# Expert stage of an attention and mixture-of-experts kernel: four loads for the first expert, VectorE alternating between normalising and finishing, one signal per finished row tile

## The chip, the core and the metric

The kernel runs on one core of a Trainium2 chip. The core has five engines with queues of their own: TensorE (PE in the rows; PEld is its weight load), VectorE (DVE), ScalarE (ACT), GpSimd (POOL) and SyncE (SP, which here only issues transfers). They meet only at semaphores: an instruction that waits holds back everything behind it on its engine. The metric is the device time of the core in microseconds (us).

## What is computed

The input x has 16 batches of 256 rows of 256 numbers, 4096 rows in all. A cross attention with 16 heads is added to x, and then a mixture of eight experts, of which each row visits one; an expert takes at most 512 rows, in order of their position.

```python
x = x + xattn(layernorm(x), ctx, ctx, mask, Wq, bq, Wk, bk, Wv, bv, Wo, bo)
# ffn of xt = layernorm(x), T = 4096 rows, E = 8 experts, C = T // E = 512 places in each
probs = softmax(xt @ wg);  idx = argmax(probs)
locations = cumsum(one_hot(idx)) - one_hot(idx)          # place of a row in its expert
mask = one_hot(idx) * (locations < C);  gate = sum(probs * mask)
exp_in  = einsum('tec,th->ech', dispatch, xt)            # rows gathered by expert and place
exp_out = einsum('ech,efh->ecf', exp_in, W) + b
x = x + einsum('tec,ecf->tf', gate * dispatch, exp_out)
```

## The kernel before

The program has two stages. The first is a pipeline over the 16 batches: normalisation, attention, residual, router. At its end GpSimd scatters every row, with its mean, its inverse deviation, its gate and its row number (260 numbers), to its place in `slots_d` in device memory; place 512*e and those after it belong to expert e. The change doesn't touch this stage.

The second stage, the expert stage, runs over the eight experts e. The 512 places of an expert are four row tiles of 128 (GT = 4), taken as two halves r of two tiles. The steps of one half are these:

- **Load** (SP): `g_rows[:, e % 6]` takes the 520 KB of a whole expert in one transfer, with the semaphore `g_landed[e]`. The first six are issued at once, when the last scatters have landed; the last two wait until the buffer is free, by `y_chain`.
- **Normalise** (VectorE, `slots_normed`, L939): one instruction for each row tile, into `g_n`, which has room for two experts; each adds one to `gn_ready`.
- **Transpose** (TensorE, `slots_T`, L1198): two transposes for each row tile, four for a half, into bank 0 or bank 1; they wait for `gn_ready`.
- **Copy** (ScalarE, L728): from the bank into `g_T`, which also has room for two experts.
- **Product** (TensorE, L1212): four fp32 products, which the trace shows as eight matmuls, into one of four banks; `y_made` counts the halves.
- **Finish** (VectorE, L954 and L960): `g_y` is the bank plus the expert's bias, for both tiles; then, for each tile, `g_out` is gate times `g_y` plus the row itself. `y_chain` counts these.
- **Scatter** (GpSimd, L574): one indirect transfer for each row tile from `g_out` to the output, 32 in all. `g_out` has room for two experts, so VectorE waits for `y_out` before it fills a room again; that wait stands at the copy of the row numbers into `g_tok` (L949).

The orders are written out by hand. TensorE transposes both halves of expert 0, and then, for each half (e, r) in turn, makes the product of (e, r) and the transposes of (e+1, r) behind it. VectorE normalises experts 0, 1 and 2 first, and then, for each expert e, finishes both halves of e and normalises expert e+3. These are the loops at L942 to L962 and L1202 to L1216.

Of the kernel before, what the change touches and what calls it, by code (L numbers as in the profile page):

```python
# [5 lines left out]
P = 128  # L6
ALU = mybir.AluOpType
# [16 lines left out]
def xattn_moe(nc, x, ctx_t, mask, wq, bq, wk, bk, wv, bv, wo, bo, wg, w_exp_t, b_exp, out):  # L24
    B, S, D = x.shape
    E = wg.shape[1]
# [15 lines left out]
    MEAN, RSTD, GATE, TOK = D, D + 1, D + 2, D + 3  # L42
    GT = CAP // P
    FARR = 4
    FARS = T // (FARR * P)
    GR = 6
# [11 lines left out]
    with ExitStack() as es:  # L58
        def sb(name, shape, dt=F32):
            return es.enter_context(nc.sbuf_tensor(name, shape, dt))  # L60

        def sem(name):
            return es.enter_context(nc.semaphore(name))
# [67 lines left out]
        g_rows = sb("g_rows", [P, GR, GT, ROW])  # L131
# [4 lines left out]
        be_sb = sb("be_sb", [P, E, D])  # L136
# [8 lines left out]
        g_out = spare[2].rearrange("p (s g n) -> p s g n", s=2, g=GT)  # L145
        g_y = sb("g_y", [P, 2, D])
# [22 lines left out]
        store_out = [sem(f"store_out{s}") for s in range(RING)]  # L169
        scat_out = [sem(f"scat_out{s}") for s in range(RING)]  # L170
        g_landed = [sem(f"g_landed{e}") for e in range(E)]
        y_out = [sem(f"y_out{s}") for s in range(2)]

        pool_const = sem("pool_const")
# [39 lines left out]
        gT_made = sem("gT_made")  # L214
        gT_ready = sem("gT_ready")
        y_made = sem("y_made")
        y_chain = sem("y_chain")
# [13 lines left out]
        def g_bank(e, r):  # L231

            return ((P2[0], P2[1]), (CB, M[0]))[e % 2][r]
# [53 lines left out]
        def _(sp):  # L287
# [104 lines left out]
            for s in range(RING):  # L392
                n = len(range(s, B, RING))
                sp.wait_ge(scat_out[s], 32 * (n + 1))
            sp.wait_ge(took["O"], B)
            slots_v = slots_d.rearrange("(e g p) c -> e p g c", e=E, p=P)
            for e in range(E):
                if e >= GR:
                    sp.wait_ge(y_chain, 4 * (e - GR + 1))
                sp.dma_start(g_rows[:, e % GR], slots_v[e]).then_inc(g_landed[e], 16)  # L400
            for s in range(2):
                sp.wait_ge(y_out[s], 16 * GT * (E // 2))
# [2 lines left out]
        def _(pool):  # L405
# [163 lines left out]
                pool.wait_ge(store_out[s], 16 * (len(range(s, B, RING)) + 1))  # L569
            for e in range(E):  # L570
                for t in range(GT):
                    if t % 2 == 0:
                        pool.wait_ge(y_chain, 4 * e + 2 * (t // 2 + 1))
                    g.indirect_dma_start(out_rows, bass.IndirectOffsetOnAxis(ap=g_tok[:, e, t:t + 1], axis=0),  # L574
                                         g_out[:, e % 2, t, :], None, bounds_check=T - 1, oob_is_err=False
                                         ).then_inc(y_out[e % 2], 16)
# [154 lines left out]
        def _(dve):  # L731
            v = nc.vector
# [198 lines left out]

            dve.wait_ge(we_landed, 16 * (1 + E // 2))

            def slots_normed(e):
                dve.wait_ge(g_landed[e], 16)
                if e >= 2:
                    dve.wait_ge(gT_made, 2 * (e - 1))
                for t in range(GT):
                    v.tensor_scalar(g_n[:, e % 2, t], g_rows[:, e % GR, t, 0:D], g_rows[:, e % GR, t, MEAN:MEAN + 1],  # L939
                                    g_rows[:, e % GR, t, RSTD:RSTD + 1], ALU.subtract, ALU.mult).then_inc(gn_ready, 1)  # L940

            slots_normed(0)  # L942
            slots_normed(1)
            for e in range(E):
                if e + 2 < E:
                    slots_normed(e + 2)
                if e >= 2:
                    dve.wait_ge(y_out[e % 2], 16 * GT * (e // 2))
                v.tensor_copy(g_tok[:, e], g_rows[:, e % GR, :, TOK])  # L949
                for r in range(2):  # L950
                    dve.wait_ge(y_made, 2 * e + r + 1)
                    if 2 * e + r:
                        dve.wait_ge(y_chain, 4 * e + 2 * r)
                    v.tensor_tensor(g_y[:, :, :], g_bank(e, r)[:, :].rearrange("p (q n) -> p q n", q=2),  # L954
                                    be_sb[:, e].rearrange("p (o n) -> p o n", o=1).to_broadcast([P, 2, D]),
                                    ALU.add).then_inc(y_chain, 1)
                    dve.wait_ge(y_chain, 4 * e + 2 * r + 1)
                    for q in range(2):
                        t = 2 * r + q
                        o = v.scalar_tensor_tensor(out=g_out[:, e % 2, t], in0=g_y[:, q], scalar=g_rows[:, e % GR, t, GATE:GATE + 1],  # L960
                                                   in1=g_rows[:, e % GR, t, 0:D], op0=ALU.mult, op1=ALU.add)
                    o.then_inc(y_chain, 1)  # L962

        @block.tensor
        def _(pe):
# [226 lines left out]
            def slots_T(e, r):  # L1192
                if e >= 1:
                    pe.wait_ge(gT_ready, 2 * (e - 1) + r + 1)
                for q in range(2):
                    pe.wait_ge(gn_ready, GT * e + 2 * r + q + 1)
                    for c in range(KC):
                        o = t_.transpose(P1[r][:, c * S + q * P:c * S + (q + 1) * P],  # L1198
                                         g_n[:, e % 2, 2 * r + q, c * P:(c + 1) * P], ident[:, :])
                o.then_inc(gT_made, 1)  # L1200
# [4 lines left out]
            for e in range(E):  # L1205
                for r in range(2):
                    pe.wait_ge(gT_ready, 2 * e + r + 1)
                    if e >= 2:
                        pe.wait_ge(y_chain, 4 * (e - 2) + 2 * r + 1)
                    for q in range(2):  # L1210
                        for c in range(KC):
                            o = t_.matmul(g_bank(e, r)[:, q * D:(q + 1) * D], g_T[:, e % 2, r, c, q * P:(q + 1) * P],  # L1212
                                          weT[:, e, c, :], start=(c == 0), stop=(c == KC - 1))
                    o.then_inc(y_made, 1)
                    if e + 1 < E:
                        slots_T(e + 1, r)  # L1216
# [39 lines left out]
```

## Time and profile before

| | us |
|---|---|
| median of three timed runs | 469.59 (469.37 to 470.34) |
| the profiled execution: own time | 470.42 |
| the profiled execution: span of its instructions | 468.7 |
| last scatter of the first stage issued at | 406.00 |
| loads of the expert stage issued from | 408.24 |
| first product / first scatter to the output / last one start at | 414.44 / 420.80 / 461.53 |

Times in the rows are counted from the start of the span. 1.72 us of the execution's own time lie outside of the span. An instruction's time runs from its start to its end, and neighbours on one engine overlap, so a group's time is shorter than the sum over its instructions. The number in square brackets at the end of a timeline row is the engine's idle time just before, with what released it; "PEclk" is the granted clock of TensorE as a share of its 2.4 GHz, so 0.50 is its lower level of 1.2 GHz. In the names, `ks` stands for `g_n`, `g_T` and `g_out` alike, which lie in that tensor's memory.

### The profile page before, as it was taken

The page shows a single profiled execution, that of the slowest core. Times are in us where ns is not written, and L with a number is a line of the kernel's source. Part 1 is how long each engine was busy: PE and PEld are TensorE (multiplying, and loading weights), DVE is VectorE, ACT ScalarE, POOL GpSimd, SP SyncE. Part 2 cuts the span into 40 slices and gives each one's busy share as a digit, 9 for nine tenths or more (in the row PEclk, how much of TensorE's full clock was granted, in tenths as well). Part 3 has the DMA queues.
Part 4 walks back from the last instruction along what each step waited for, and adds up shares of the span by engine and source line. Part 5 has one row for each costly group of instructions (what it writes and reads, how often), then busy time and mean ns, then how long its engine had stood idle before and what let it go on. Part 6 is the DMA issues. An engine that isn't in the chain of part 4 may idle for free.

```text
span 468.7 us, 12248 instructions
## 1 busy us (share of the span) xinstructions
PE 406.5 (87%) x3588; PEld 299.8 (64%) x3588; DVE 356.3 (76%) x937; ACT 280.3 (60%) x565; POOL 286.2 (61%) x487
## 2 busy tenths in 40 slices
PE   0568889999999999999999999999999995179940
PEld 0453656777677777768676777677766655168830
DVE  6318757878988898888989878989788755259860
ACT  2441767777877778687868677777777671022200
POOL 3666637565677676777767677677662543407773
PEclk9965989999999999999999999999999997569985
DMA  6577672635344453636362634445362321185221
GB/s 201 171 243 252 224 197 73 174 82 151 103 150 117 140 142 120 173 104 190 88 192 68 183 87 142 116 135 136 116 170 83 115 71 43 29 266 171 98 100 56
DMA packets 59787, 64.10 MB, mean 137 GB/s; under 512 B 6532, under 2 KB 56678, under 8 KB 59619
## 3 DMA queue, kind: packets, MB, share of 16 engines
q1 hardware_dynamic: 54690, 51.01, 38.3%
q0 software_dynamic: 4224, 12.08, 7.0%
q10 hardware_dynamic: 832, 0.53, 0.4%
q8 instruction: 19, 0.31, 0.3%
q14 instruction: 22, 0.17, 0.1%
HBM read 21.59 MB, written 16.93 MB: 82 GB/s over the span
## 4 chain that ended last, share of the span: by engine, by line
PE 76%; DVE 9%; DMA 5%; issue 4%; POOL 3%; ACT 2%; POOLq 0%; DVEq 0%; SPq 0%
PE bank L993 20%; PE bank L1040 15%; PE bank L1010 13%; PE bank L1024 12%; PE bank L984 8%; PE bank L1118 3%; DVE g_y L954 2%; DMA out<-ks,g_tok 2%; DVE ks L960 1%; DMA qs<-nm_rows 1%; POOL out L574 1%; PE bank L1212 1%; PE bank L1051 1%; DVE mx L767 1%; DVE ks L939 1%
## 5 line engine op out<-in xcount | busy, mean ns | idle before, releaser
L767 DVE TENSOR_REDUCE mx<-bank 128x2 f32<-128x512 f32 x256 | 165.7, 685 | 35.0 <-PE bank L1024 32.9
L597 ACT ACTIVATE probs<-bank 128x512 f32<-128x512 f32 x256 | 139.0, 595 | 56.3 <-PE bank L1010 54.6
L1024 PE MATMUL bank<-ks,qs 99*128 99x256 bf16 x512 | 101.3, 281 | 1.1 <-DVE mx L767 1.1
L1010 PE MATMUL bank<-qs,ks 102*128 102x256 bf16 x512 | 98.3, 275 | 1.8 <-DMA qs<-nm_rows 1.7
L1040 PE MATMUL bank<-probs,v_sb 128*32 128x256 f32 x1024 | 82.1, 393 | 0.0
L474 POOL TENSOR_TENSOR qk<-qk,parts 128x512 f32<-128x512 f32 x32 | 37.4, 1170 | 47.4 <-ACT parts L643 42.7
L1010 PEld LDWEIGHTS bank<-qs,ks 102*128 102x128 bf16 x512 | 40.9, 100 | 34.6 <-issue 22.2
L1024 PEld LDWEIGHTS bank<-ks,qs 99*128 99x128 bf16 x512 | 48.6, 99 | 18.2 <-issue 6.0
L574 POOL DMA_INDIRECT out<-ks,g_tok x32 | 32.3, 1008 | 23.3 <-DVE ks L960 14.1
L540 POOL DMA_INDIRECT slots_d<-rows,sloti x32 | 33.0, 1032 | 13.8 <-issue 7.2
L633 ACT ACTIVATE qk<-bank,bias_qk 128x256 f32<-128x256 f32 x64 | 26.9, 471 | 24.3 <-PE bank L993 24.3
L481 POOL TENSOR_TENSOR parts<-qk,parts 128x512 bf16<-128x512 f32 x32 | 37.2, 1161 | 2.6 <-ACT parts L649 2.6
L1040 PEld LDWEIGHTS bank<-probs,v_sb 128*32 128x32 f32 x1024 | 20.3, 108 | 23.9 <-issue 19.4
L466 POOL TENSOR_TENSOR xnT<-xnT_full,xnT 128x512 fp32r<-128x512 f32 x16 | 20.4, 1274 | 24.9 <-ACT xnT L612 24.9
L782 DVE TENSOR_SCALAR xn<-x_sb,mv,rs 128x256 f32<-128x256 f32 x32 | 25.9, 850 | 8.6 <-POOL rs L492 8.6
L1212 PE MATMUL bank<-weT,ks 128*128 128x256 f32 x128 | 32.0, 397 | 0.0
L728 ACT ACTIVATE ks<-bank 128x512 f32<-128x512 f32 x16 | 9.6, 599 | 36.2 <-PE bank L1198 36.2
L993 PE MATMUL bank<-cT,g_rows 128*128 128x256 f32 x192 | 29.4, 307 | 0.8 <-POOL cT L459 0.8
L993 PEld LDWEIGHTS bank<-g_rows,anT 128*128 128x128 f32 x192 | 24.0, 191 | 7.7 <-issue 5.8
L984 PE MATMUL bank<-ident,xn 128*128 128x128 f32 x64 | 11.9, 314 | 19.7 <-DVE xn L782 19.6
L993 PE MATMUL bank<-g_rows,anT 128*128 128x256 f32 x192 | 27.4, 292 | 1.4 <-DVE anT L804 1.4
L993 PE MATMUL bank<-xnT,g_rows 128*128 128x256 f32 x192 | 27.4, 293 | 0.2 <-POOL xnT L466 0.2
(108 smaller groups left out, 738.7 us busy)
## 6 DMA issues: line engine op xcount, KB each, us to landing
ks<-parts SPq DMA_DIRECT2D x96, 128.0 KB, 2.4
qs<-parts SPq DMA_DIRECT2D x96, 128.0 KB
slots_d<-weT POOLq DMA_DIRECT2D x8, 520.0 KB, 5.4
g_rows<-slots_d SPq DMA_DIRECT2D x8, 520.0 KB, 5.3
x_sb<-in_x SPq DMA_DIRECT2D x16, 256.0 KB, 3.9
c_sb<-in_ctx SPq DMA_DIRECT2D x16, 256.0 KB, 3.6
xr<-in_x SPq DMA_DIRECT2D x16, 256.0 KB, 2.9
out<-rows SPq DMA_DIRECT2D x16, 256.0 KB, 3.7
```

Source lines behind the costliest of these rows:

```text
L474: g.tensor_tensor(qk[:, side], qk[:, side], parts[:, side, 0], ALU.subtract).then_inc(rest_done[task], 1)
L481: g.tensor_tensor(parts[:, side, 2], qk[:, side], parts[:, side, 1], ALU.subtract).then_inc(split_done[task], 1)
L540: g.indirect_dma_start(slots_d, bass.IndirectOffsetOnAxis(ap=sloti[:, s, t:t + 1], axis=0), rows[:, s, t, :], None, bounds_check=T - 1, oo ...
L574: g.indirect_dma_start(out_rows, bass.IndirectOffsetOnAxis(ap=g_tok[:, e, t:t + 1], axis=0), g_out[:, e % 2, t, :], None, bounds_check=T - ...
L597: a.activation(probs[:, n % 4], P2[n % 2][:, :], ACT.Exp, scale=SCALE).then_inc(exp_done, 1)
L767: v.tensor_reduce(mx[:, h // HH, :, h % HH], P1[h % 2][:, :].rearrange("p (q t) -> p q t", q=TC), AX.X, ALU.max, negate=True).then_inc(max ...
L984: r = t_.transpose(o[:, c * S + t * P:c * S + (t + 1) * P], src(c, t), ident[:, :])
L993: r = t_.matmul(o[:, n * S:(n + 1) * S], lhs(lp, c, n), rhs(rp, c, n), start=(c == 0 and u == 0), stop=(c == KC - 1 and u == len(PARTS) - 1))
L1010: r = t_.matmul(P2[n % 2][:, j * S:(j + 1) * S], ks[0:KROWS, slot, h, c * P:(c + 1) * P], qs[0:KROWS, slot, h, :], start=True, stop=True)
L1024: r = t_.matmul(P1[h % 2][:, q * S:(q + 1) * S], qs[0:XROW, s, h, q * P:(q + 1) * P], ks[0:XROW, s, h, :], start=True, stop=True)
L1040: r = t_.matmul(CB[32 * j:32 * j + 32, (g % 2) * S:(g % 2 + 1) * S], v_sb[:, s, c, 4 * g + j, :], probs[:, n % 4, (j % 2) * S:(j % 2 + 1) ...
L1212: o = t_.matmul(g_bank(e, r)[:, q * D:(q + 1) * D], g_T[:, e % 2, r, c, q * P:(q + 1) * P], weT[:, e, c, :], start=(c == 0), stop=(c == KC ...
```

## The change

- **Load.** Expert 0 comes in four transfers of one row tile each, with the semaphores `first_landed[0]` to `[3]`. Experts 1 to 7 are loaded as before.
- **Order of VectorE.** `slots_normed(e, r)` now normalises half an expert, two tiles. VectorE normalises the two halves of expert 0, and then, for each half (e, r) in turn, finishes (e, r) and normalises (e+1, r). The finishing moves into a function, `slots_out`.
- **Signals.** `y_chain` now counts three for a half instead of two: the sum, the first tile, the second tile. Each of GpSimd's scatters waits for its own tile, where before the first of two waited for both. The other waits on `y_chain` (SP, TensorE) get the new numbers and stand at the same places.

The diff in full:

```diff
--- before.py
+++ after.py
@@ -169,6 +169,7 @@
         store_out = [sem(f"store_out{s}") for s in range(RING)]
         scat_out = [sem(f"scat_out{s}") for s in range(RING)]
         g_landed = [sem(f"g_landed{e}") for e in range(E)]
+        first_landed = [sem(f"first_landed{t}") for t in range(GT)]
         y_out = [sem(f"y_out{s}") for s in range(2)]
 
         pool_const = sem("pool_const")
@@ -394,9 +395,11 @@
                 sp.wait_ge(scat_out[s], 32 * (n + 1))
             sp.wait_ge(took["O"], B)
             slots_v = slots_d.rearrange("(e g p) c -> e p g c", e=E, p=P)
-            for e in range(E):
+            for t in range(GT):
+                sp.dma_start(g_rows[:, 0, t], slots_v[0, :, t]).then_inc(first_landed[t], 16)
+            for e in range(1, E):
                 if e >= GR:
-                    sp.wait_ge(y_chain, 4 * (e - GR + 1))
+                    sp.wait_ge(y_chain, 6 * (e - GR + 1))
                 sp.dma_start(g_rows[:, e % GR], slots_v[e]).then_inc(g_landed[e], 16)
             for s in range(2):
                 sp.wait_ge(y_out[s], 16 * GT * (E // 2))
@@ -569,8 +572,7 @@
                 pool.wait_ge(store_out[s], 16 * (len(range(s, B, RING)) + 1))
             for e in range(E):
                 for t in range(GT):
-                    if t % 2 == 0:
-                        pool.wait_ge(y_chain, 4 * e + 2 * (t // 2 + 1))
+                    pool.wait_ge(y_chain, 6 * e + 3 * (t // 2) + t % 2 + 2)
                     g.indirect_dma_start(out_rows, bass.IndirectOffsetOnAxis(ap=g_tok[:, e, t:t + 1], axis=0),
                                          g_out[:, e % 2, t, :], None, bounds_check=T - 1, oob_is_err=False
                                          ).then_inc(y_out[e % 2], 16)
@@ -931,35 +933,41 @@
 
             dve.wait_ge(we_landed, 16 * (1 + E // 2))
 
-            def slots_normed(e):
-                dve.wait_ge(g_landed[e], 16)
+            def slots_normed(e, r):
+                if e and r == 0:
+                    dve.wait_ge(g_landed[e], 16)
                 if e >= 2:
-                    dve.wait_ge(gT_made, 2 * (e - 1))
-                for t in range(GT):
+                    dve.wait_ge(gT_made, 2 * (e - 2) + r + 1)
+                for t in (2 * r, 2 * r + 1):
+                    if e == 0:
+                        dve.wait_ge(first_landed[t], 16)
                     v.tensor_scalar(g_n[:, e % 2, t], g_rows[:, e % GR, t, 0:D], g_rows[:, e % GR, t, MEAN:MEAN + 1],
                                     g_rows[:, e % GR, t, RSTD:RSTD + 1], ALU.subtract, ALU.mult).then_inc(gn_ready, 1)
 
-            slots_normed(0)
-            slots_normed(1)
+            def slots_out(e, r):
+                c = 6 * e + 3 * r
+                dve.wait_ge(y_made, 2 * e + r + 1)
+                if c:
+                    dve.wait_ge(y_chain, c)
+                v.tensor_tensor(g_y[:, :, :], g_bank(e, r)[:, :].rearrange("p (q n) -> p q n", q=2),
+                                be_sb[:, e].rearrange("p (o n) -> p o n", o=1).to_broadcast([P, 2, D]),
+                                ALU.add).then_inc(y_chain, 1)
+                dve.wait_ge(y_chain, c + 1)
+                for q in range(2):
+                    t = 2 * r + q
+                    v.scalar_tensor_tensor(out=g_out[:, e % 2, t], in0=g_y[:, q], scalar=g_rows[:, e % GR, t, GATE:GATE + 1],
+                                           in1=g_rows[:, e % GR, t, 0:D], op0=ALU.mult, op1=ALU.add).then_inc(y_chain, 1)
+
+            slots_normed(0, 0)
+            slots_normed(0, 1)
             for e in range(E):
-                if e + 2 < E:
-                    slots_normed(e + 2)
                 if e >= 2:
                     dve.wait_ge(y_out[e % 2], 16 * GT * (e // 2))
                 v.tensor_copy(g_tok[:, e], g_rows[:, e % GR, :, TOK])
                 for r in range(2):
-                    dve.wait_ge(y_made, 2 * e + r + 1)
-                    if 2 * e + r:
-                        dve.wait_ge(y_chain, 4 * e + 2 * r)
-                    v.tensor_tensor(g_y[:, :, :], g_bank(e, r)[:, :].rearrange("p (q n) -> p q n", q=2),
-                                    be_sb[:, e].rearrange("p (o n) -> p o n", o=1).to_broadcast([P, 2, D]),
-                                    ALU.add).then_inc(y_chain, 1)
-                    dve.wait_ge(y_chain, 4 * e + 2 * r + 1)
-                    for q in range(2):
-                        t = 2 * r + q
-                        o = v.scalar_tensor_tensor(out=g_out[:, e % 2, t], in0=g_y[:, q], scalar=g_rows[:, e % GR, t, GATE:GATE + 1],
-                                                   in1=g_rows[:, e % GR, t, 0:D], op0=ALU.mult, op1=ALU.add)
-                    o.then_inc(y_chain, 1)
+                    slots_out(e, r)
+                    if e + 1 < E:
+                        slots_normed(e + 1, r)
 
         @block.tensor
         def _(pe):
@@ -1206,7 +1214,7 @@
                 for r in range(2):
                     pe.wait_ge(gT_ready, 2 * e + r + 1)
                     if e >= 2:
-                        pe.wait_ge(y_chain, 4 * (e - 2) + 2 * r + 1)
+                        pe.wait_ge(y_chain, 6 * (e - 2) + 3 * r + 1)
                     for q in range(2):
                         for c in range(KC):
                             o = t_.matmul(g_bank(e, r)[:, q * D:(q + 1) * D], g_T[:, e % 2, r, c, q * P:(q + 1) * P],
```

VectorE at the beginning of the expert stage (`ks` is written by the normalising and by the second finishing instruction), before:

```order
L939 TENSOR_SCALAR ks<-g_rows 128x256 x12
L949 CAST g_tok<-g_rows 128x4
L954 TENSOR_TENSOR g_y<-bank2,be_sb 128x512
L960 SCALAR_TENSOR_TENSOR ks<-g_y,g_rows 128x256 x2
L954 TENSOR_TENSOR g_y<-bank3,be_sb 128x512
L960 SCALAR_TENSOR_TENSOR ks<-g_y,g_rows 128x256 x2
L939 TENSOR_SCALAR ks<-g_rows 128x256 x4
```

Twelve tiles, three experts, are normalised ahead of the first finish. And now, at the same place:

```order
L944 TENSOR_SCALAR ks<-g_rows 128x256 x4
L966 CAST g_tok<-g_rows 128x4
L952 TENSOR_TENSOR g_y<-bank2,be_sb 128x512
L958 SCALAR_TENSOR_TENSOR ks<-g_y,g_rows 128x256 x2
L944 TENSOR_SCALAR ks<-g_rows 128x256 x2
L952 TENSOR_TENSOR g_y<-bank3,be_sb 128x512
L958 SCALAR_TENSOR_TENSOR ks<-g_y,g_rows 128x256 x2
L944 TENSOR_SCALAR ks<-g_rows 128x256 x2
```

The tiles of expert 1 now stand behind the finishes of expert 0, two behind each half, and so on for every later expert.

TensorE at the beginning of the expert stage of the changed kernel (banks 0 and 1 take transposes, 2 to 5 products):

```order
L1206 MATMUL bank0<-ident,ks 128x128 x4
L1206 MATMUL bank1<-ident,ks 128x128 x4
L1220 MATMUL bank2<-weT,ks 128x256 x4
L1206 MATMUL bank0<-ident,ks 128x128 x4
L1220 MATMUL bank3<-weT,ks 128x256 x4
L1206 MATMUL bank1<-ident,ks 128x128 x4
L1220 MATMUL bank4<-weT,ks 128x256 x4
```

Nothing moved here: the kernel before has the same rows at L1198 and L1212. The fourth row holds the transposes of the first half of expert 1; the fifth, the product of the second half of expert 0, stands behind them.

## Rows read from the trace of the kernel before

**Rows 1.** Chain of waits, expert stage: start us, us, what.

```profile
408.24 3.77 DMA g_rows<-slots_d
412.11 0.42 DVE ks L939
...
420.82 0.70 DVE g_y L954
...
461.53 0.97 POOL out L574
```

**Rows 2.** Timeline of POOL: start us, us, instruction [idle before <-releaser].

```profile
420.80 0.97 POOL L574 DMA_INDIRECT out<-ks,g_tok  x1 [13.82 <-DVE ks L960]
422.07 1.20 POOL L574 DMA_INDIRECT out<-ks,g_tok  x1 [0.30 <-issue]
...
461.53 0.97 POOL L574 DMA_INDIRECT out<-ks,g_tok  x1 [0.30 <-issue]
```

**Rows 3.** Line L574 as a group: duration ns min/median/max, first and last start.

```profile
L574 POOL DMA_INDIRECT out<-ks,g_tok x32: 969/976/1202, 420.8 to 461.5; - x32
```

**Rows 4.** Timeline of PE, same columns, beginning of the expert stage.

```profile
412.67 1.94 PE L1198 MATMUL bank<-ident,ks 128*128 128x128 f32 x8 [10.08 <-DVE ks L939]
414.44 3.78 PE L1212 MATMUL bank<-weT,ks 128*128 128x256 f32 x8
418.01 1.04 PE L1198 MATMUL bank<-ident,ks 128*128 128x128 f32 x4
418.87 1.92 PE L1212 MATMUL bank<-weT,ks 128*128 128x256 f32 x8
420.62 0.60 PE L1198 MATMUL bank<-ident,ks 128*128 128x128 f32 x4
421.05 1.89 PE L1212 MATMUL bank<-weT,ks 128*128 128x256 f32 x8
```

**Rows 5.** Timeline of DVE, same columns, beginning of the expert stage.

```profile
418.26 0.69 DVE L954 TENSOR_TENSOR g_y<-bank,be_sb 128x512 f32<-128x512 f32 x1 [1.78 <-PE bank L1212]
418.98 0.88 DVE L960 SCALAR_TENSOR_TENSOR ks<-g_y,g_rows 128x256 f32<-128x256 f32 x2
420.82 0.69 DVE L954 TENSOR_TENSOR g_y<-bank,be_sb 128x512 f32<-128x512 f32 x1 [0.95 <-PE bank L1212]
421.54 0.88 DVE L960 SCALAR_TENSOR_TENSOR ks<-g_y,g_rows 128x256 f32<-128x256 f32 x2
422.34 1.38 DVE L939 TENSOR_SCALAR ks<-g_rows 128x256 f32<-128x256 f32 x4
```

**Rows 6.** Lines L939 and L960 as groups: duration ns min/median/max, first and last start.

```profile
L939 DVE TENSOR_SCALAR ks<-g_rows x32: 405/406/414, 412.1 to 442.0; 128x256 f32<-128x256 f32 x32
L960 DVE SCALAR_TENSOR_TENSOR ks<-g_y,g_rows x32: 477/484/500, 419.0 to 456.5; 128x256 f32<-128x256 f32 x32
```

**Rows 7.** Line L400, SP's issue of the loads: duration ns min/median/max, starts.

```profile
L400 SPq DMA_DIRECT2D g_rows<-slots_d x8: 359/504/1132, 408.2 to 427.1; - x8
```

**Rows 8.** Page, part 6: a transfer by SP of 128 KB, median us to landing.

```profile
ks<-parts SPq DMA_DIRECT2D x96, 128.0 KB, 2.4
```

**Rows 9.** Windows of 4 us: busy us of each engine, PEclk, DMA share, GB/s.

```profile
388.00:392.00 4.00, 2.13 (x18) 2.08 (x19) 1.96 (x10) 1.19 (x2) 0.54 (x3) 0.95 0.00 0
392.00:396.00 4.00, 2.17 (x12) 2.08 (x10) 2.45 (x13) 0.21 (x1) 3.07 (x5) 0.50 0.37 126
396.00:400.00 4.00, 2.39 (x14) 2.28 (x14) 2.04 (x12) 0.60 (x1) 0.79 (x5) 0.50 0.00 0
416.00:420.00 4.00, 4.00 (x16) 3.32 (x15) 2.05 (x6) 0.60 (x1) 0.00 (x0) 0.64 0.77 246
436.00:440.00 4.00, 4.00 (x24) 3.56 (x23) 3.70 (x10) 1.20 (x2) 3.09 (x4) 1.00 0.27 93
```

**Rows 10.** Timeline of PE, same columns, end of the first stage.

```profile
388.45 0.63 PE L984 MATMUL bank<-ident,an 128*128 128x128 f32 x4 [0.46 <-DVE an L795]
...
388.97 0.19 PE L1133 MATMUL bank<-seen,onesm 128*128 128x8 bf16 x2
390.58 2.09 PE L993 MATMUL bank<-g_rows,anT 128*128 128x256 f32 x12 [1.42 <-DVE anT L804]
```

## The prediction, made before the changed kernel ran

> **What bounds the kernel now.** I read the chain of waits first. In the expert stage it runs from the loads at 408.24 through the first normalising (412.11), the first product and the first finish (`g_y` at 420.82) to the last scatter of GpSimd at 461.53 [rows 1]. Then I read the timeline of GpSimd. From its first scatter at 420.80, 13.82 us after the one before, to the last at 461.53 [rows 2], it issues 32 scatters [rows 3]: (461.53 - 420.80) / 31 = 1.31 us each, of which 0.97 is the instruction and 0.30 its issue. GpSimd is thus the pacemaker: 2.62 us for a half expert of two row tiles. TensorE is a little faster. A half's product starts 2.18 us after the one before (418.87, 421.05) once the clock is up, and it has no pause [rows 4]. VectorE keeps well ahead, because three experts were normalised before the first finish. So the stage costs a beginning (408.24 to 420.80), 32 scatters at their own pace, and an end of 468.7 - 461.53 = 7.17 us after the last one starts.
>
> **What the change removes.** Two things at the beginning, once each.
> First, a row tile needs its own transfer only. The whole load took 412.11 - 408.24 = 3.87 us until VectorE started [rows 1]. A 128 KB transfer of this queue lands after 2.4 us [rows 8], so tile 0 is there at about 410.7. The other three follow at SP's issue pace, 0.36 to 1.13 us each, median 0.50 [rows 7]; the last lands at 410.7 + 3 x 0.50 = 412.2 (411.8 to 414.1). TensorE makes the transposes of all four tiles before the first product. It started 412.67 - (412.11 + 0.41) = 0.15 us after the end of a normalising [rows 4, 6], and a transpose took 1.77 / 8 = 0.22 at the lower clock [rows 4]. The first product then starts at 412.2 + 0.41 + 0.15 + 2 x 0.22 = 413.2 instead of 414.44: a gain of 1.2 us, between 1.6 and a loss of 0.7.
> Second, the first scatter no longer waits for the second tile's instruction, whose start is 0.40 behind the first's (two take 0.88, one 0.48 [rows 5, 6]). That is 0.40 us. The rest of the new signals is hidden: GpSimd waits longer for data than for its neighbour's tile.
>
> **What the change moves, and what that costs.** VectorE now normalises (e+1, r) only after it has finished (e, r), and for the finish it needs the product of (e, r). TensorE's order is as it was: behind the product of (e, r) stand the transposes of (e+1, r), and behind those the product of the next half. The transposes wait for the normalising, and the next product is queued behind them though its own input is ready. So the cover is gone that the three experts normalised ahead gave, and the two engines take turns: product, finish, normalise, transpose, product. One turn, counted from one `g_y` to the next:
> - `g_y` and two finishing instructions until VectorE can begin normalising: 422.34 - 420.82 = 1.52 [rows 5].
> - The first tile normalised: 0.41 [rows 6]; TensorE starts 0.15 later: 2.08. The second tile is done at 1.52 + (1.38 - 0.41) / 3 + 0.41 = 2.25, with 0.32 as the distance of two starts [rows 5].
> - At the lower clock the four transposes run on without a pause: 2.08 + 4 x 0.22 = 2.96. At the higher clock the last two wait for the second tile: 2.25 + 0.15 + 2 x 0.11 = 2.62, with (421.05 - 420.62) / 4 = 0.11 for one [rows 4].
> - The product and its signal: 418.26 - 414.44 = 3.82 at the lower clock [rows 4, 5], 1.89 + 0.03 = 1.92 at the higher [rows 4].
> One turn is thus 6.78 us at 1.2 GHz and 4.54 us at 2.4 GHz, against GpSimd's 2.62. Whichever clock it is, GpSimd stops being the bound. There are 14 such turns, from the first half of expert 0 to the first half of expert 7; the last half has nothing normalised behind it.
> Hidden in each turn: ScalarE's copy (its half is multiplied one turn later), the copy of the row numbers (VectorE waits for the product then), the waits for `y_out` (at this pace the scatters of two experts ago have long landed) and the loads of experts 6 and 7, which SP now issues later, but several experts ahead of their use.
>
> **Which clock.** In the kernel before, TensorE never pauses in this stage, and the clock, low at the beginning, is granted in full (0.64 in the window from 416, where PE is busy for all of 4.00 us; 1.00 at 436) [rows 9]. In the new loop TensorE pauses about 2.08 us in every turn. The nearest rows are the end of the first stage: there PE was busy 2.13 of 4 us, in bursts with pauses of 0.46 and 1.42 us, and the granted clock fell from 2.4 to 1.2 GHz inside that window (0.95, then 0.50) [rows 9, 10]. At 2.39 of 4 us it stayed low in the window from 396 [rows 9]. The loop at the higher clock would be busy for some 2.4 of 4.54 us, much like the stretch in which the clock fell. At the lower clock it is busy for 4.7 of 6.78 us in one piece; the last rise came after some 6 us with next to no pause, from 412.67 on. I take the lower clock, with the worth of one whole half at the higher (6.78 - 4.54 = 2.2 us) taken off for rises that catch a part of some halves.
>
> The Trainium skill (TensorE: Matmul & The Clock Gate, section "Why this matters for your kernels") ties the loss of the clock to one long gap between bursts of matmuls. By that rule alone a loop with short gaps would keep the full clock, and the sum would be that of the first rival, 494 us. The trace speaks against it here, since the fall in the window from 388 came with no pause above 1.42 us [rows 10].
>
> **The sum**, on the profiled execution. First `g_y`: 413.2 + 3.82 = 417.0. Fourteen turns at 6.78: 94.9, so 511.9 for the first half of expert 7. Its last half is multiplied 418.01 - 414.44 = 3.57 later [rows 4]: 515.5. The first tile is finished after 0.72 + 0.48 = 1.20 [rows 5, 6]; GpSimd, idle, took 420.80 - (418.98 + 0.88) = 0.94 from there to its scatter [rows 2, 5]; the second scatter comes 1.31 later: 519.0. With the end of 7.17 the span is 526.1 us, and with the 1.72 outside of it 527.8. Less 2.2 for the rises: 525.6. The profiled execution lies 470.42 - 469.59 = 0.83 above the median, so the median should be about 525: 55 us, or 12%, slower than before.
>
> **The rivals.**
> - *The clock stays high.* For it: pauses of 2.08 us only. Against it: the fall described above. Price: 417.0 + 14 x 4.54 = 480.6; the last `g_y` follows 1.75 later (two halves of VectorE's work), then 1.20 + 0.94 + 1.31 + 7.17 = 10.6 gives 493.0, with 1.72 and less 0.83 about 494. Chance 0.08.
> - *The clock changes to and fro*, half of the turns at each level: 527.8 - 7 x 2.24 - 0.83 = about 511. For it: an unbroken piece of 4.7 us in each slow turn, which may lift the clock, and a pause behind it, which lets it fall again. Chance 0.11.
> - *Faster: the turns don't bind.* If TensorE didn't have to wait for VectorE in every half, GpSimd would stay the pacemaker, and the 1.2 + 0.4 = 1.6 us of the beginning would remain: 468.0. The point from which it decides is a turn of 2.62 us. VectorE's own 1.52 + 0.73 = 2.25 in a turn and the product's 1.89 at the higher clock make 4.14 already, one after the other, so this needs them side by side, which the two orders exclude. Chance 0.03, with the case that the loop is shorter than I see.
> - *The pieces don't land earlier*, because SP issues four transfers one after the other: the beginning is then up to 0.7 us later than now instead of 1.2 earlier, and the forecast up to 1.9 us higher. This is inside the range.
>
> **How the numbers follow.** The forecast, a turn near 6.8 us, has 0.78. Its own range is 518 to 531: 14 turns with 0.2 us of error each are 2.8 us, the beginning adds 0.4 to -1.9, and up to three halves at the higher clock take away 6.7. To hold the time 8 times in 10 the range goes down to 510, which takes in about half of the mixed case; what is left out is the higher clock, the rest of the mixed case and the faster case, some 0.17, and little above 531. Slower by more than 0.2% (0.9 us, about what a measurement of this kernel can tell from no change) is 0.97, since both clocks and their mixture are slower; within it 0.01; faster 0.02.
>
> **What would show it.** Right: in the expert stage TensorE's transposes have a pause of about 2 us before them in every half, released by VectorE's normalising; VectorE waits for the product in every half; `g_y` comes every 6.8 us; GpSimd issues two scatters 1.3 us apart and then waits about 4 us; PEclk is near 0.5 there. The first normalising starts near 410.7 and the first product near 413.2. Wrong in the clock: `g_y` every 4.5 us and PEclk near 1. Wrong altogether: GpSimd's scatters 1.3 us apart throughout, or transposes of (e+1, r) that start before the finish of (e, r) has ended.

## The result and the profile after

| | us |
|---|---|
| before, median of four runs | 469.96 (469.37 to 470.57) |
| changed, median of four runs | 512.35 (510.48 to 519.21) |
| ratio, 95% interval | 1.0888 (1.0845 to 1.0932) |
| profiled execution of the changed kernel: own time, span | 519.21, 517.4 |

The change makes the kernel 9% slower. The profiled execution is the longest of the four, 6.9 us above the median, and the ratio leaves it out; its mean granted clock is the lowest of the four, 0.883 (see the last experiment).

First the page of the changed kernel: the span, each engine's busy time and share, and the granted clock in 40 slices.

```profile
span 517.4 us, 12251 instructions
...
PE 433.1 (84%) x3588; PEld 314.0 (61%) x3588; DVE 357.0 (69%) x937; ACT 279.9 (54%) x565; POOL 286.1 (55%) x487
...
PEclk9966899999999999999999999999996575575577
```

VectorE and GpSimd work as long as before (356.3 and 286.2 us there), in a longer span. TensorE is busy 26.6 us longer with the same 3588 instructions: it works slower, and the last digits of the clock, low and changing in the expert stage, show why. Next, who waited for whom in the expert stage (us in total, times, longest):

```profile
POOL out L576 <- DVE ks L958: 65.4, 15, 11.5
DVE g_y L952 <- PE bank L1220: 59.0, 16, 4.4
...
PE bank L1206 <- DVE ks L944: 38.3, 16, 8.3
```

VectorE waits for all 16 products, TensorE for a normalising 16 times, and GpSimd for VectorE. One turn of it, from the timeline of the changed kernel:

```profile
435.72 0.69 DVE L952 TENSOR_TENSOR g_y<-bank,be_sb 128x512 f32<-128x512 f32 x1 [4.37 <-PE bank L1220]
436.45 0.88 DVE L958 SCALAR_TENSOR_TENSOR ks<-g_y,g_rows 128x256 f32<-128x256 f32 x2
437.24 0.73 DVE L944 TENSOR_SCALAR ks<-g_rows 128x256 f32<-128x256 f32 x2
437.73 1.10 POOL L576 DMA_INDIRECT out<-ks,g_tok  x1 [4.25 <-DVE ks L958]
...
437.80 1.09 PE L1206 MATMUL bank<-ident,ks 128*128 128x128 f32 x4 [2.12 <-DVE ks L944]
...
438.68 3.62 PE L1220 MATMUL bank<-weT,ks 128*128 128x256 f32 x8
...
439.13 0.97 POOL L576 DMA_INDIRECT out<-ks,g_tok  x1 [0.30 <-issue]
442.34 0.69 DVE L952 TENSOR_TENSOR g_y<-bank,be_sb 128x512 f32<-128x512 f32 x1 [4.29 <-PE bank L1220]
```

Read it downwards. `g_y` at 435.72, normalising from 437.24, transposes from 437.80 after a pause of 2.12 us, the product from 438.68, the next `g_y` at 442.34: 6.62 us in which TensorE and VectorE work one after the other, with little overlap. In [rows 4] the products start 2.18 us apart. GpSimd, whose scatters had 0.30 us between them in [rows 2], waits 4.25 us before this pair.

The beginning of the stage in the changed kernel, same view, and the landing times of the four loads:

```profile
409.14 1.76 SPq L399 DMA_DIRECT2D g_rows<-slots_d  x4
...
411.27 0.41 DVE L944 TENSOR_SCALAR ks<-g_rows 128x256 f32<-128x256 f32 x1 [6.52 <-DMA g_rows<-slots_d]
...
414.26 2.92 PE L1220 MATMUL bank<-weT,ks 128*128 128x256 f32 x8
...
417.21 0.69 DVE L952 TENSOR_TENSOR g_y<-bank,be_sb 128x512 f32<-128x512 f32 x1 [3.41 <-PE bank L1220]
...
419.36 0.97 POOL L576 DMA_INDIRECT out<-ks,g_tok  x1 [11.47 <-DVE ks L958]
```

```profile
DMA to landing us min/median/max: 2.0/2.5/2.8
```

The first stage ended 0.9 us later in this execution, so times are counted from the first load's issue. The first product comes after 5.12 us instead of 6.20, the first scatter after 10.22 instead of 12.56 [rows 1, 2, 4]. The change does what it says at the beginning, and gains 2.3 us there: 1.08 by the earlier start of the product, 0.39 by the signal per tile, and the rest, 0.87, because the clock rose during the first product, which took 2.92 us instead of 3.78.

### The profile page after: what moved, and what is told of

The parts are those of the page before. It is cut to its first block, busy times and chain, and to the rows that moved or that the text cites. A ratio compares the mean times of both kernels' runs of the same rounds, so it can differ in the third digit from the quotient of the medians.

```text
span 517.4 us, 12251 instructions
## 1 busy us (share of the span) xinstructions
PE 433.1 (84%) x3588; PEld 314.0 (61%) x3588; DVE 357.0 (69%) x937; ACT 279.9 (54%) x565; POOL 286.1 (55%) x487
## 4 chain that ended last, share of the span: by engine, by line
PE 79%; DVE 9%; issue 4%; DMA 3%; POOL 2%; ACT 2%; POOLq 0%; SPq 0%; DVEq 0%
PE bank L1001 18%; PE bank L1048 13%; PE bank L1018 12%; PE bank L1032 11%; PE bank L1220 9%; PE bank L992 8%; PE bank L1126 3%; PE bank L1206 3%; DVE ks L958 2%; DVE g_y L952 2%; DMA qs<-nm_rows 1%; DVE ks L944 1%; PE bank L1059 1%; DVE xn L784 1%; DVE mx L769 1%
## 5 line engine op out<-in xcount | busy, mean ns | idle before, releaser
L1220 PE MATMUL bank<-weT,ks 128*128 128x256 f32 x128 | 52.2, 584 | 0.0
L952 DVE TENSOR_TENSOR g_y<-bank,be_sb 128x512 f32<-128x512 f32 x16 | 11.1, 691 | 59.0 <-PE bank L1220 59.0
L1206 PE MATMUL bank<-ident,ks 128*128 128x128 f32 x64 | 15.5, 386 | 38.3 <-DVE ks L944 38.3
L1220 PEld LDWEIGHTS bank<-weT,ks 128*128 128x128 f32 x128 | 38.1, 311 | 7.8
L1206 PEld LDWEIGHTS bank<-ident,ks 128*128 128x128 f32 x64 | 9.3, 187 | 47.8 <-issue 46.3
L469 POOL TENSOR_TENSOR xnT<-xnT_full,xnT 128x512 fp32r<-128x512 f32 x16 | 20.3, 1271 | 25.4 <-ACT xnT L614 25.4
```

## The experiments

All eight compare with the kernel before, run beside them on the same chip: median 469.59 us (468.44 to 471.88, 25 runs) for the first four, 469.64 (467.90 to 471.31, 23 runs) for the others.

**Normalising ahead of the finish.** The two blocks of a half are swapped; nothing else changes.

```diff
                 for r in range(2):
-                    slots_out(e, r)
                     if e + 1 < E:
                         slots_normed(e + 1, r)
+                    slots_out(e, r)
```

> The changed kernel with one swap on VectorE: in each half, the normalising of (e+1, r) stands ahead of the finish of (e, r) instead of behind it. Pieces and signals per tile stay. Theory A (VectorE and TensorE take turns because the normalising stands behind the finish): TensorE never waits for a normalising after the first expert, scatters come 1.3 us apart again, and only the gain of the beginning is left, 2.3 us in the trace of the changed kernel (first scatter 10.2 us after the first load was issued, 12.6 before): 467 to 469 us. Theory B (the loss comes from the signal per tile or from four loads, GpSimd or SP waiting more often): nothing of that is changed, so 505 to 520 us.

Measured: 469.22 us (467.05 to 470.57), ratio 0.9985 (0.9961 to 1.0009). Theory B falls: the four loads and the signal per tile are all there, and the loss is gone. TensorE's waits for a normalising are down from 38.3 to 11.6 us, 8.3 of it for the first load:

```profile
POOL out L576 <- DVE ks L958: 14.5, 6, 12.7
...
PE bank L1206 <- DVE ks L944: 11.6, 5, 8.3
```

Three later waits of 0.7 to 0.9 us remain, where none was expected. The gain was expected to be 2.3 us and is 0.4, which this measurement can't tell from none. In its trace the fourth piece landed late, the whole first product ran at the low clock (3.62 us against 2.92 in the changed kernel), and the first scatter came 11.46 us after the first load's issue, a gain of 1.1 only.

**Alternating, one half further ahead.** Three halves are normalised first; behind the finish of a half stands the normalising of the third half after it.

```diff
             slots_normed(0, 0)
             slots_normed(0, 1)
+            slots_normed(1, 0)
...
                     slots_out(e, r)
-                    if e + 1 < E:
-                        slots_normed(e + 1, r)
+                    if 2 * e + r + 3 < 2 * E:
+                        slots_normed(e + 1 + r, 1 - r)
```

> The changed kernel with VectorE still alternating finish and normalise, but one half further ahead: three halves are normalised first, and behind the finish of a half stands the normalising of the half after the next two. Theory A: alternating as such costs nothing; the product of the next half now runs beside the finish, and a turn is the longer of TensorE's 2.17 us and VectorE's 2.25 us with signals, both under GpSimd's 2.62: 467 to 470 us. If alternating itself were the cause (theory C: any normalising between two finishes delays the scatters), it would stay over 490 us.

Measured: 468.34 us (466.45 to 470.35), ratio 0.9961 (0.9938 to 0.9984): 0.4% faster than the kernel before, with an interval that leaves out 1. VectorE still alternates, so alternating as such is not the cause; it is that VectorE is too little ahead for TensorE's order. Timeline of this kernel:

```profile
416.06 0.69 DVE L952 TENSOR_TENSOR g_y<-bank,be_sb 128x512 f32<-128x512 f32 x1 [1.06 <-PE bank L1221]
...
416.30 1.89 PE L1221 MATMUL bank<-weT,ks 128*128 128x256 f32 x8
...
416.79 0.88 DVE L958 SCALAR_TENSOR_TENSOR ks<-g_y,g_rows 128x256 f32<-128x256 f32 x2
417.59 0.73 DVE L944 TENSOR_SCALAR ks<-g_rows 128x256 f32<-128x256 f32 x2
418.11 0.46 PEld L1207 LDWEIGHTS bank<-ident,ks 128*128 128x128 f32 x4 [0.32 <-issue]
418.14 0.67 PE L1207 MATMUL bank<-ident,ks 128*128 128x128 f32 x4
...
418.23 0.69 DVE L952 TENSOR_TENSOR g_y<-bank,be_sb 128x512 f32<-128x512 f32 x1
```

The product of the next half (416.30) now runs beside the finish (416.06 to 417.67), and `g_y` comes 2.17 us later instead of 6.62. GpSimd sets the pace again: its 32 scatters, from 418.21 to 459.04, start (459.04 - 418.21) / 31 = 1.32 us apart.

**Idle products in the pause.** Four fp32 products into an unused bank, behind each product of the changed kernel, keep TensorE busy while VectorE works. Their results go nowhere.

```diff
                     o.then_inc(y_made, 1)
                     if e + 1 < E:
+                        for _ in range(4):
+                            t_.matmul(M[1][:, 0:D], ident[:, :], weT[:, 0, 0, :], start=True, stop=True)
+                    if e + 1 < E:
                         slots_T(e + 1, r)
```

> The changed kernel with four idle fp32 products (128x256, into a bank that nobody reads, eight matmuls in the trace) behind each product, so that TensorE is busy through most of its pause of 2.12 us: 1.74 us of them at 2.4 GHz. Theory A with the clock as the second part: the clock stays at 2.4 GHz after the first turn or two, every turn is 4.5 us, and the time is 493 to 499 us although TensorE does more. If the clock plays no part (the turn is 6.2 us for another reason), the filler changes nothing or adds to it: 510 to 535 us.

Measured: 495.38 us (494.58 to 496.49), ratio 1.0540 (1.0494 to 1.0586). With the same orders and more work for TensorE, the time falls by 512.35 - 495.38 = 17 us. Timeline of PE and DVE of this kernel, then two of its windows (busy us of each engine, PEclk, DMA share, GB/s):

```profile
420.88 1.89 PE L1225 MATMUL bank<-weT,ident 128*128 128x256 f32 x8
423.16 0.67 PE L1206 MATMUL bank<-ident,ks 128*128 128x128 f32 x4 [0.39 <-DVE ks L944]
423.67 1.89 PE L1220 MATMUL bank<-weT,ks 128*128 128x256 f32 x8
```

```profile
421.08 0.69 DVE L952 TENSOR_TENSOR g_y<-bank,be_sb 128x512 f32<-128x512 f32 x1 [2.26 <-PE bank L1220]
...
425.60 0.69 DVE L952 TENSOR_TENSOR g_y<-bank,be_sb 128x512 f32<-128x512 f32 x1 [2.18 <-PE bank L1220]
```

```profile
424.00:428.00 4.00, 3.61 (x19) 2.85 (x18) 2.22 (x5) 0.46 (x1) 1.56 (x3) 1.00 0.47 144
...
476.00:480.00 4.00, 3.61 (x19) 2.87 (x18) 1.82 (x6) 0.60 (x1) 2.08 (x2) 1.00 0.11 38
```

TensorE's pause is 0.39 us, the clock stays at 2.4 GHz, and a turn is 425.60 - 421.08 = 4.52 us. All 14 turns of this trace have a pause of 0.39 us, and the clock is 1.00 in every window from 416 to 484. So the loss of the change, 42.4 us, has two parts: the turns alone cost 25.4, net of what the beginning gains, and the clock that falls in the loop 17 (20 by the second measurement of the changed kernel, 515.81 us, below).

**VectorE's order undone.** Two experts normalised first and each later one two ahead, as before the change; four loads and signals per tile stay.

```diff
-            slots_normed(0, 0)
-            slots_normed(0, 1)
+            for e in range(2):
+                slots_normed(e, 0)
+                slots_normed(e, 1)
             for e in range(E):
+                if e + 2 < E:
+                    slots_normed(e + 2, 0)
+                    slots_normed(e + 2, 1)
...
                     slots_out(e, r)
-                    if e + 1 < E:
-                        slots_normed(e + 1, r)
```

> The changed kernel with the order of VectorE undone: two experts normalised first and each later one two experts ahead, as before; four pieces for expert 0 and one signal per tile stay. Theory A: the whole loss goes; the gain of the beginning stays in part, since VectorE must normalise twelve tiles, for which two more experts have to land, ahead of the first finish: 467.5 to 470 us. Theory B: 505 to 520 us.

Measured: 470.50 us (468.72 to 472.29), ratio 1.0013 (0.9990 to 1.0036). The loss is gone as expected, but so is the gain (467.5 to 470 us was expected). VectorE's timeline there tells where it went:

```profile
415.96 1.38 DVE L944 TENSOR_SCALAR ks<-g_rows 128x256 f32<-128x256 f32 x4 [1.05 <-DMA g_rows<-slots_d]
417.26 0.16 DVE L970 CAST g_tok<-g_rows 128x4 uint32<-128x4 f32 x1
417.33 0.68 DVE L952 TENSOR_TENSOR g_y<-bank,be_sb 128x512 f32<-128x512 f32 x1
```

The first product had ended at 415.11, but expert 2 had to land and be normalised first, so `g_y` started at 417.33. With four loads only, the wait moves from expert 0's load to expert 2's. The pieces and a shorter lead of VectorE bring something only together.

**Idle products before the first load lands.** The kernel one half further ahead, with twelve idle products on TensorE in the 8.5 us in which it waits for the first load.

```diff
             pe.wait_ge(we_landed, 16 * (1 + E // 2))
+            pe.wait_ge(took["O"], B)
+            for _ in range(12):
+                t_.matmul(M[1][:, 0:D], ident[:, :], weT[:, 0, 0, :], start=True, stop=True)
             for r in range(2):
                 slots_T(0, r)
```

> The kernel with VectorE one half further ahead, and twelve idle fp32 products (24 matmuls in the trace, into a bank that nobody reads) on TensorE before the first transposes, in the 8.5 us in which it waits for the first load. If the low clock of the first product is what the beginning costs beside the load, the product runs at 2.4 GHz throughout (1.9 us instead of 3.05) and the first scatter comes about 1.1 us earlier after the first load's issue than the 10.3 us of the same kernel without the filler: 466.5 to 468 us. If the filler makes the transposes late instead, 468.5 to 470 us.

Measured: 468.05 us (466.06 to 469.16), ratio 0.9968 (0.9953 to 0.9982). Timeline of PE:

```profile
401.33 8.47 PE L1214 MATMUL bank<-weT,ident 128*128 128x256 f32 x24
...
411.60 1.89 PE L1224 MATMUL bank<-weT,ks 128*128 128x256 f32 x8
```

The first product runs at the full clock (1.89 us), and the first scatter comes 415.68 - 407.11 = 8.57 us after the first load's issue, 1.7 earlier than without the filler. Some of it is given back: the 31 intervals after it take 41.45 us instead of 40.83. That execution is the shortest of the twelve. By the medians this kernel and the one without filler can't be told apart, so the 1.1 us expected from the clock are not shown; both are 0.3 to 0.4% faster than the kernel before.

**TensorE's order moved instead.** VectorE as in the changed kernel; the transposes of (e+1, r) stand behind the product of the next half.

```diff
                     o.then_inc(y_made, 1)
-                    if e + 1 < E:
-                        slots_T(e + 1, r)
+                    if (e or r) and e + r < E:
+                        slots_T(e + r, 1 - r)
```

> The changed kernel with VectorE's order as it is there, and TensorE's moved instead: the transposes of (e+1, r) stand behind the product of the half after (e, r), no longer ahead of it. Theory A (the loss comes from the two orders together, the next product queued behind transposes that wait for VectorE): product and finish run side by side again. A turn is then TensorE's product 1.74, transposes 0.43 and the copy by ScalarE, which now lies in the way, 0.75: 2.9 us, a little over GpSimd's 2.62: 472 to 478 us at the high clock. If VectorE's order alone were the cause: 500 us or more, which the low clock could give too (5.2 us a turn); the trace then tells by the clock.

Measured: 475.07 us (474.67 to 477.40), ratio 1.0131 (1.0098 to 1.0164). Timeline of this kernel:

```profile
440.63 0.60 PE L1206 MATMUL bank<-ident,ks 128*128 128x128 f32 x4
440.83 0.69 DVE L952 TENSOR_TENSOR g_y<-bank,be_sb 128x512 f32<-128x512 f32 x1 [0.78 <-PE bank L1220]
...
441.26 0.60 ACT L730 ACTIVATE ks<-bank 128x512 f32<-128x512 f32 x1 [2.52 <-PE bank L1206]
...
441.91 1.99 PE L1220 MATMUL bank<-weT,ks 128*128 128x256 f32 x8 [0.69 <-ACT ks L730]
...
443.95 0.69 DVE L952 TENSOR_TENSOR g_y<-bank,be_sb 128x512 f32<-128x512 f32 x1 [0.86 <-PE bank L1220]
```

With VectorE's order untouched, a turn is 3.12 us (2.9 expected), now with ScalarE's copy in the way. So neither engine's order alone is the cause: it is that the next product is queued behind transposes that wait for the finish.

**One load for expert 0.** The kernel one half further ahead, without the pieces.

```diff
-            for t in range(GT):
-                sp.dma_start(g_rows[:, 0, t], slots_v[0, :, t]).then_inc(first_landed[t], 16)
-            for e in range(1, E):
+            for e in range(E):
...
-                if e and r == 0:
+                if r == 0:
                     dve.wait_ge(g_landed[e], 16)
...
-                    if e == 0:
-                        dve.wait_ge(first_landed[t], 16)
```

> The kernel with VectorE one half further ahead, with expert 0 loaded in one transfer again. By the traces the pieces bring the first product from 6.20 to about 5.1 us after the first load's issue: without them this kernel is 0.9 to 1.3 us slower than with them, 469 to 470 us, no different from the kernel before. If the pieces bring nothing: 468 to 468.5 us, as with them.

Measured: 469.65 us (467.96 to 470.28), ratio 0.9990 (0.9975 to 1.0005), the same as before the change. With the pieces this kernel has 468.34 us, so they are worth some 1.3 us, as expected, though the two were measured on different chips. The traces agree: the first scatter comes 11.57 us after the first load's issue here, and 10.28 with the pieces.

**The changed kernel once more.**

> The changed kernel once more, for how its time goes with the clock granted. If its spread (510.5 to 519.2 us so far) comes from how many of the 14 turns run at the low clock, every execution with a lower mean clock is longer, and the turns in the trace are 6.6 us where the clock is 0.50 throughout and shorter elsewhere: 509 to 519 us again. If the spread is noise of the first stage, as in the kernel before, it stays within 3 us and clock and time go apart.

Measured: 515.81 us (508.59 to 518.96), ratio 1.0931 (1.0869 to 1.0994). All eight executions of the changed kernel, with the mean granted clock of the span:

| clock | 0.883 | 0.885 | 0.889 | 0.894 | 0.900 | 0.901 | 0.904 | 0.905 |
|---|---|---|---|---|---|---|---|---|
| us | 519.21 | 518.96 | 516.01 | 515.61 | 511.35 | 513.34 | 510.48 | 508.59 |

But for one pair, time and clock go together, over 10.6 us, where the kernel before spreads over 3.4 and the one with idle products, whose clock holds, over 1.9. That points to the clock for most of the spread; which turns the shorter executions ran at the high clock is not shown, as the two traces are each of the longest execution of its four. In both traces the turns come in a pattern that repeats every six: three of 6.6 us, then one of 5.8, one of 6.2 and one of 5.7 to 5.8, 37.6 us in all. The last of the 14 turns differs in this execution: it took 504.23 - 499.71 = 4.52 us at a granted clock of 0.93, the same as with the idle products, though nothing was added here.

```profile
499.71 0.69 DVE L952 TENSOR_TENSOR g_y<-bank,be_sb 128x512 f32<-128x512 f32 x1 [3.54 <-PE bank L1220]
...
504.23 0.69 DVE L952 TENSOR_TENSOR g_y<-bank,be_sb 128x512 f32<-128x512 f32 x1 [2.18 <-PE bank L1220]
```

## Why the prediction was right, and what it mis-sized

The forecast was about 525 us, 55 more than before; 512.35 was measured, 42.4 more. The cause is the one forecast, but the size is off: the median lies below the forecast's own range of 518 to 531, and is inside 510 to 531 only because that range had been widened to take in about half of a rival. That the range held is in part luck.

- **The turn-taking** was right, and all of its terms but one. At the low clock the trace has 1.52 us from `g_y` to the normalising, 2.08 to the transposes and 2.96 to the product, the figures of the prediction. The product and its signal took 3.66 instead of 3.82, so a turn is 6.62 instead of 6.78. The 3.82 came from the first product of the stage, whose weight load began with it (both at 414.44); in the loop the weight load begins 0.21 us ahead of the product (438.47 and 438.68), which may be the difference. At the high clock, shown by the idle products, it is 4.52 instead of 4.54, and the time of 495.38 us is that of the rival *the clock stays high* (494).
- **The clock** was mis-sized. The step that failed is "with the worth of one whole half at the higher (6.78 - 4.54 = 2.2 us) taken off for rises": the rises were worth far more. In the profiled execution the 14 turns from 417.21 to 504.38 take 87.17 us. Six of them are of 6.61 or 6.62 us; the other eight, of 5.69 to 6.20, each have the high clock in a part. Against 14 times 6.62 that is 5.5 us less, where the prediction took off 2.2. The median is 6.9 shorter still, where the prediction took off 0.83; that most of this is the clock's too is argued from the mean clocks above, not seen in a trace. By its number the median lies at the forecast of the rival *to and fro* (511), to which the prediction gave 0.11; but in the trace the high clock covers parts of turns, worth 5.5 / (6.62 - 4.52) = 2.6 whole ones, not half of the 14. Windows of the changed kernel show the change from level to level within a few turns:

```profile
416.00:420.00 4.00, 1.89 (x10) 1.37 (x9) 2.22 (x5) 0.00 (x0) 0.64 (x1) 0.93 1.09 364
...
432.00:436.00 4.00, 3.68 (x10) 2.42 (x8) 0.28 (x1) 0.60 (x1) 1.17 (x2) 0.50 0.19 66
...
460.00:464.00 4.00, 1.88 (x9) 1.19 (x8) 2.30 (x6) 0.20 (x1) 0.98 (x1) 0.91 0.03 9
```

- **The sum** on the profiled execution: 517.4 us of span against 526.1 - 2.2 = 523.9. The first `g_y` is 0.2 later, as the first stage ended 0.9 later. The turns are 5.5 shorter than 94.9 - 2.2 = 92.7: 2.2 by the turn of 6.62 instead of 6.78, and 3.3 by the clock. From the first half of expert 7 to the last scatter it is 5.84 instead of 3.57 + 1.20 + 0.94 + 1.31 = 7.02, as the last product ran mostly at the high clock. The end is 7.18 us, as before (7.17). In the working of the range the beginning's error has the wrong sign: it adds -0.4 to +1.9, so the upper end comes out near 530 and not 531.
- **The beginning** was right in its terms: the first tile 2.13 us after the issue (2.4 by the 128 KB row), the first product at 5.12 (5.0 predicted), GpSimd's first scatter 0.94 us after the first tile's finish. That the first product would run at the low clock throughout was not: it took 2.92 us and not 3.78.
- **The rivals.** The faster one did not come about, but its price was near: 468.0 us, and the kernel one half further ahead, in which the turns don't bind, has 468.34. The one on the pieces fell: normalising starts 2.13 us after the first load's issue, before it was 3.87.
- **The rule of the Trainium skill** on the clock (TensorE: Matmul & The Clock Gate, section "Why this matters for your kernels") warns of long idle gaps between bursts of matmuls; taken alone, it would have kept 2.4 GHz in a loop with short gaps. The trace of the changed kernel doesn't bear that out: 1.2 GHz is granted for six whole turns, and no pause of TensorE in the loop is above 2.12 us (from the end of one product to the start of the next it is 3.00 us, with the transposes in between). With pauses of 0.39 us the clock stayed up, which agrees with the rule.

## What to carry to other kernels

When two engines work on the same items, look at both queues at once: an item's first step on one engine must stand ahead of the wait for the item before it on the other, or they take turns, however short each step is. Count how many items the first engine is ahead; here half an expert decided between 468 and 512 us. And a pause that costs TensorE its clock is paid twice, so price such a loop at both levels, and with the change between them.

## What the runs showed of the hardware

The clock can move to and fro within one steady loop. In a turn at the low level TensorE is busy for about 4.5 us and pauses for 2.12 us; the turns of one execution run at 1.2 GHz, or partly at 2.4, in a pattern that repeats every six turns in both traces, but for the last turn of one. Executions of the same program differ by 10.6 us, and, but for one pair, the shorter have the higher mean granted clock (0.883 to 0.905). Extra work can make a kernel faster: 56 idle fp32 products took 17 us off. What decides at which turn the clock rises, and how the turns of the shorter executions ran, is not settled by these runs.
